# Perceiver block: small loads on ScalarE's queue, another order of splits, context transposes and first head steps

### Which function is being tuned?

```python
def _L0_xattn_ref(x, latents, mask, g1, b1, g2, b2, Wq, Wkv, Wout):   # x: the context; latents: layer-normed x
    xn = layer_norm(x, g1, b1)
    ln_lat = layer_norm(latents, g2, b2)
    q = ln_lat @ Wq
    kv = jnp.concatenate([xn, ln_lat], axis=1) @ Wkv
    k, v = jnp.split(kv, 2, axis=-1)
    q, k, v = (to_heads(q), to_heads(k), to_heads(v))                 # 16 heads of 64
    weight = jnp.einsum('bhld,bhnd->bhln', q * scale, k * scale)
    weight = jnp.where(full_mask[:, None, None, :], weight, neg)      # the latents are always kept
    weight = softmax(weight)
    out = jnp.einsum('bhln,bhnd->bhld', weight, v)
    return out.transpose(0, 2, 1, 3).reshape(b, l, heads * dim_head) @ Wout
...
x = x + _L0_xattn_ref(ctx_1024, _layernorm(x), mask_BxS2_bk0, ...)
x = x + _L0_attn_ref(_layernorm(x), ...)      # cosine attention, then an MLP of 1,024
x = x + _L0_ffn_ref(_layernorm(x), ...)       # 8 experts, the best 2 of each token
```

### What was edited?

The small loads (norm weights, biases, gate) are issued by ScalarE instead of SyncE, and the context masks are loaded behind Wv. The second half of the latents' scale and bias is done by VectorE. The small transposes, which also bring the columns of the later norms, move from the middle of the queries into step 3. Each batch's context transposes follow one of the latents' projections; two of batch 0's key projections move from ahead of the steps into FILL. VectorE takes all norms ahead of the splits, and the low part of Wv goes from GpSimd to VectorE. GpSimd's memsets come ahead of its roots. In each step the weighted sum of values follows the transposes directly, ahead of the step's projections, where it stood between two of them. The first output projection is issued ahead of the last step's transposes. Lines that serve the other path, declarations and the cutting of helpers are left out here.

```diff
--- before.py
+++ after.py
 
-    G_COL, G_LAT, G_SMALL = 0, 1, 4
-    G_Q = (2, 3, 5, 6)
-    PRO_BANK = (0, 1, 2, 3, 6, 4, 5)
+    G_COL, G_LAT = 0, 1
+    G_Q = (2, 3, 4, 5)
+    PRO_BANK = (0, 1, 2, 3, 6, 7)
+    LAT_BANK = (1, 4)
+    TURN_BANK = (2, 3, 6, 7)
+    SMALL_STEP = 3
     PRO = len(PRO_BANK)
...
-    PROJ = [("k", "lat", g) for g in range(QUADS)] + [("k", 0, g) for g in range(QUADS)]
+    PROJ = [("k", "lat", g) for g in range(QUADS)] + [("k", 0, 0), ("k", 0, 1)]
+    AHEAD = len(PROJ)
     FILL = (
-        (("v", "lat", (0, 0)), ("v", 0, (0, 0)), ("v", 0, (1, 0))),
+        (("k", 0, 2), ("k", 0, 3), ("v", "lat", (0, 0))),
+        (("v", 0, (0, 0)), ("v", 0, (1, 0))),
         (("v", "lat", (0, 1)), ("v", 0, (0, 1))),
-        (("v", 0, (1, 1)), ("k", 1, 0)),
+        (("k", 1, 0), ("v", 0, (1, 1))),
         (("k", 1, 1), ("k", 1, 2)),
-        (("k", 1, 3), ("v", 1, (0, 0))),
-        (("v", 1, (1, 0)), ("v", 1, (0, 1))),
-        (("v", 1, (1, 1)), ("k", 2, 0)),
+        (("v", 1, (0, 0)), ("v", 1, (1, 0))),
+        (("k", 1, 3), ("v", 1, (0, 1))),
+        (("k", 2, 0), ("v", 1, (1, 1))),
         (("k", 2, 1), ("k", 2, 2)),
-        (("k", 2, 3), ("v", "lat", (1, 0))),
-        (("v", 2, (0, 0)), ("v", 2, (1, 0))),
-        (("v", "lat", (1, 1)), ("v", 2, (0, 1))),
-        (("v", 2, (1, 1)), ("k", 3, 0)),
+        (("v", "lat", (1, 0)), ("v", 2, (0, 0)), ("v", 2, (1, 0))),
+        (("k", 2, 3), ("v", 2, (0, 1))),
+        (("k", 3, 0), ("v", "lat", (1, 1)), ("v", 2, (1, 1))),
         (("k", 3, 1), ("k", 3, 2)),
-        (("k", 3, 3), ("v", 3, (0, 0))),
-        (("v", 3, (1, 0)), ("v", 3, (0, 1))),
+        (("v", 3, (0, 0)), ("v", 3, (1, 0))),
+        (("k", 3, 3), ("v", 3, (0, 1))),
         (("v", 3, (1, 1)),),
...
-            for at, name in ((0, "L0_xattn_g2"), (DT, "L0_xattn_b2")):
-                sp.dma_start(gb2_rows[at:at + DT, :], t[name].rearrange("(t p) -> t p", p=P)).then_inc(ld_cols2, 16)
...
-            sp.dma_start(vec_rows[V_EB1:V_MB1, :], t["L0_ffn_b1"].rearrange("e (t p) -> (e t) p", p=P)).then_inc(ld_vec, 16)
-            for at, name in ((V_MB1, "L0_attn_b1"), (V_LN1W, "L0_attn_ln1_w"), (V_LN1B, "L0_attn_ln1_b"),
-                             (V_LN2W, "L0_attn_ln2_w"), (V_LN2B, "L0_attn_ln2_b"), (V_G1, "L0_xattn_g1"),
-                             (V_B1, "L0_xattn_b1")):
-                n = t[name].shape[0] // P
-                sp.dma_start(vec_rows[at:at + n, :], t[name].rearrange("(t p) -> t p", p=P)).then_inc(ld_vec, 16)
-            for at, name in ((0, "L0_attn_W_Q"), (NH, "L0_attn_W_K")):
-                sp.dma_start(qkg_rows[at:at + NH, :], t[name].rearrange("i d a -> i (d a)")).then_inc(ld_qkg, 16)
-            sp.dma_start(qkg_rows[2 * NH:NQKG, :], t["L0_ffn_w_gate"]).then_inc(ld_qkg, 16)
...
             sp.wait_ge(plan_ready, 1)
-            starts = [sp.value_load(plan[0:1, b:b + 1], min_val=0, max_val=N - WINDOW) for b in range(B)]
             with sp.If(sp.value_load(plan[0:1, B:B + 1], min_val=0, max_val=1) == 1):
-                load_context(keys, ST, mask_u8, starts)
+                starts = []
+                for b in range(B):
+                    starts.append(sp.value_load(plan[0:1, b:b + 1], min_val=0, max_val=N - WINDOW))
+                    load_tokens(keys, b, ST, starts[b])
                 load_values_weight()
+                for b in range(B):
+                    load_mask(mask_u8, b, ST, starts[b])
                 load_outputs_weight()
...
-                root(0)
-                root(1)
-                high_keys(0)
-                root(2)
-                high_keys(1)
-                root(3)
-
-                pool.wait_ge(pro_act, PRO)
...
                 pool.sem_inc(pad_ready, 1)
+                for b in range(B):
+                    root(b)
+                high_keys(0)
+                high_keys(1)
                 pool.wait_ge(ld_mask, 16 * B)
...
                 high_keys(2)
                 high_keys(3)
-                for n in range(2):
-                    half = slice(n * INNER // 2, (n + 1) * INNER // 2)
-                    pool.wait_ge(wv_high, n + 1)
-                    pool.tensor_tensor(Wv_low[:, :, half], Wv[:, :, half], Wv_high[:, :, half], ALU.subtract).then_inc(wv_low, 1)
...
-            pe.wait_ge(ld_cols2, 32)
-            pe.transpose(bank[PRO_BANK[G_COL]][:, 0:2 * DT], gb2_rows[:], ident[0:2 * DT, 0:2 * DT]).then_inc(pro_done, 1)
+            pe.wait_ge(ld_cols2, 64)
+            pe.transpose(bank[PRO_BANK[G_COL]][:, 0:4 * DT], gb_rows[:], ident[0:4 * DT, 0:4 * DT]).then_inc(pro_done, 1)
             pe.wait_ge(z_lat_ready, 1)
             for d in range(DT):
                 for tt in range(TT):
-                    last = pe.transpose(bank[PRO_BANK[G_LAT]][:, d * TOK + tt * P:d * TOK + (tt + 1) * P],
+                    last = pe.transpose(bank[LAT_BANK[d]][:, tt * P:(tt + 1) * P],
                                         z_lat[:, tt, d * P:(d + 1) * P], ident[:])
...
             pe.wait_ge(pro_act, G_LAT + 1)
-            queries(0)
-            queries(1)
-            pe.wait_ge(ld_vec, 16 * 8)
-            pe.wait_ge(ld_qkg, 16 * 3)
-            for d in range(DT):
-                pe.transpose(bank[PRO_BANK[G_SMALL]][:, d * NQKG:(d + 1) * NQKG], qkg_rows[:, d * P:(d + 1) * P], ident[0:NQKG, 0:NQKG])
-            pe.transpose(bank[PRO_BANK[G_SMALL]][:, P:P + NV], vec_rows[:], ident[0:NV, 0:NV]).then_inc(pro_done, 1)
-            queries(2)
-            queries(3)
+            pe.wait_ge(lat_half, 1)
+            for n in range(QUADS):
+                queries(n)
+
+            def turn_small():
+                pe.wait_ge(ld_vec, 16 * 6)
+                pe.wait_ge(ld_qkg, 16 * 3)
+                for d in range(DT):
+                    pe.transpose(bank[7][:, d * NQKG:(d + 1) * NQKG], qkg_rows[:, d * P:(d + 1) * P], ident[0:NQKG, 0:NQKG])
+                pe.transpose(bank[7][:, P:P + NV], vec_rows[:], ident[0:NV, 0:NV]).then_inc(small_turned, 1)
...
                     pe.wait_ge(ctx_z, b + 1)
+                    pe.wait_ge(pro_act, G_Q[b] + 1)
                     for d in range(DT):
                         for j in range(ST):
-                            last = pe.transpose(bank[b][:, (d * ST + j) * P:(d * ST + j + 1) * P], keys[:, b, j, d * P:(d + 1) * P], ident[:])
+                            last = pe.transpose(bank[TURN_BANK[b]][:, (d * ST + j) * P:(d * ST + j + 1) * P], keys[:, b, j, d * P:(d + 1) * P], ident[:])
                     last.then_inc(xt_done, 1)
...
                     here = bank[4 + n % 2]
-                    if n == 0:
-                        pe.wait_ge(pro_act, PRO)
...
                     if q == 0:
-                        pe.wait_ge(x_split, B + 1)
+                        pe.wait_ge(pro_act, PRO)
                     else:
...
                     if q == 0:
                         pe.wait_ge(pad_ready, 1)
+                        pe.wait_ge(xt_affine, 2)
...
-                n = QUADS
-                for c in range(n):
-                    project(c)
-                turn_context(0)
-                for c in range(n, 2 * n):
-                    project(c)
-                    if c - n < B - 1:
-                        turn_context(c - n + 1)
-                n *= 2
+                for b in range(B):
+                    project(b)
+                    turn_context(b)
+                for n in range(QUADS, AHEAD):
+                    project(n)
+                n = AHEAD
                 for q in range(STEPS):
                     scores(q)
                     if q >= 1:
                         turn_probs(q - 1)
-                    for m, _ in enumerate(FILL[q]):
+                    if q >= 2:
+                        attend(q - 2)
+                    if q == SMALL_STEP:
+                        pe.wait_ge(xt_affine, B)
+                        turn_small()
+                    for _ in FILL[q]:
                         project(n)
                         n += 1
-                        if m == 0 and q >= 2:
-                            attend(q - 2)
+                pe.wait_ge(ld_wout, 16)
+                pe.wait_ge(attn_ready, 2)
+                pe.wait_ge(s_evac, 2 * STEPS)
+                output_projection(0)
                 turn_probs(STEPS - 1)
                 attend(STEPS - 2)
-                pe.wait_ge(ld_wout, 16)
-                pe.wait_ge(attn_ready, 2)
-                output_projection(0)
                 attend(STEPS - 1)
                 pe.wait_ge(attn_ready, B)
                 output_projection(1)
...
+            for at, name in ((C_G2, "L0_xattn_g2"), (C_B2, "L0_xattn_b2"), (C_G1, "L0_xattn_g1"), (C_B1, "L0_xattn_b1")):
+                act.dma_start(gb_rows[at:at + DT, :], t[name].rearrange("(t p) -> t p", p=P)).then_inc(ld_cols2, 16)
+            act.dma_start(vec_rows[V_EB1:V_MB1, :], t["L0_ffn_b1"].rearrange("e (t p) -> (e t) p", p=P)).then_inc(ld_vec, 16)
```

(135 more changed lines are left out.)

### What did one profiled run look like?

How to read it: one execution, slowest core, us unless ns; L and a number is a source line. 1 busy time by engine, 2 the same in 40 slices (tenths; PEclk the granted TensorE clock), 3 DMA queues, 4 the chain that set the end, 5 groups by cost and what they waited for, 6 DMA issues and landing times.

```text
span 269.0 us, 5131 instructions
## 1 busy us (share of the span) xinstructions
PE 241.4 (90%) x1920; PEld 204.6 (76%) x1920; DVE 138.6 (52%) x368; ACT 109.2 (41%) x248; POOL 61.2 (23%) x90
## 2 busy tenths in 40 slices
PE   1799654999999999898889959999999999999994
PEld 0579642777768777775776559799998999999993
DVE  4451336663562476235523898421346767766651
ACT  2243651114423332332105000346853785766850
POOL 3230368263344334433312000141100000000000
PEclk9999985899999999999999997999999999999998
DMA  5677000000000000029405131345007587768401
GB/s 160 222 234 256 2 1 1 0 2 1 2 2 0 2 0 4 0 66 251 155 9 158 15 141 30 128 155 160 0 7 259 205 264 216 266 219 289 156 1 44
DMA packets 20861, 27.48 MB, mean 102 GB/s; under 512 B 5464, under 2 KB 16480, under 8 KB 20832
## 3 DMA queue, kind: packets, MB, share of 16 engines
q1 hardware_dynamic: 20832, 27.10, 31.5%
HBM read 26.84 MB, written 0.26 MB: 101 GB/s over the span
## 4 chain that ended last, share of the span: by engine, by line
PE 81%; DVE 9%; issue 3%; POOL 3%; ACT 2%; DMA 1%; DVEq 0%; SPq 0%; POOLq 0%
PE bank L712 11%; PE bank L703 10%; PE bank L1061 9%; PE bank L1111 8%; PE bank L757 5%; PE bank L740 4%; PE bank L727 4%; PE bank L654 4%; PE bank L1004 3%; PE bank L671 3%; PE bank L1031 3%; DVE kv L1700 3%; PE bank L1038 3%; PE bank L1011 3%; PE bank L1092 2%
## 5 line engine op out<-in xcount | busy, mean ns | idle before, releaser
L573 POOL TENSOR_SCALAR p_sb<-p_sb,rrec 128x320 f32<-128x320 f32 x32 | 34.3, 1083 | 51.5 <-DVE rrec L1532 51.5
L1229 ACT ACTIVATE p_sb<-s_sb,nmax_s 128x320 f32<-128x320 f32 x32 | 17.7, 555 | 44.8 <-DVE nmax_s L1518 44.8
L1061 PE MATMUL bank<-xg,eW 128*128 128x128 f32 x224 | 26.3, 275 | 0.0
L1061 PEld LDWEIGHTS bank<-xg,eW 128*128 128x128 f32 x224 | 25.6, 192 | 0.3 <-DVE spread L1796 0.3
L1518 DVE CUSTOM_DVE_ANT_0 s_sb<-bank,neg_mask 128x320 f32<-128x320 f32 x32 | 14.4, 488 | 20.2 <-PE bank L727 20.1
L1386 ACT ACTIVATE hT<-bank,vec_cols 128x128 f32<-128x128 f32 x56 | 18.4, 364 | 13.7 <-PE bank L1061 12.0
L703 PE MATMUL bank<-xT_high,Wk_high 128*128 128x256 f32 x80 | 17.6, 302 | 3.4 <-issue 2.7
L1543 DVE COPY v_ctx<-bank 128x512 f32<-128x512 f32 x16 | 11.1, 692 | 17.6 <-PE bank L712 17.6
L1816 DVE TENSOR_TENSOR eW_low<-eW,eW_high 128x2048 fp32r<-128x2048 f32 x7 | 16.0, 2292 | 6.6 <-ACT eW_high L1394 6.6
L1219 ACT ACTIVATE kT<-bank 128x512 f32<-128x512 f32 x16 | 9.6, 598 | 19.6 <-PE bank L703 19.6
L727 PE MATMUL bank<-kT,qT 64*64 64x320 f32 x128 | 12.9, 474 | 5.0 <-DVE xT_low L1494 4.3
(11 more groups left out here) (216 smaller groups left out, 491.9 us busy)
## 6 DMA issues: line engine op xcount, KB each, us to landing
eW<-in_L_ffn_W SPq DMA_DIRECT2D x16, 1024.0 KB, 5.3
aW<-in_L_attn_W SPq DMA_DIRECT2D x2, 1024.0 KB, 5.3
Wq<-in_L_xattn_Wq SPq DMA_DIRECT2D x2, 512.0 KB, 5.3
Wk<-in_L_xattn_Wkv SPq DMA_DIRECT2D x2, 512.0 KB, 6.4
keys<-in_ctx SPq DMA_DIRECT2D x4, 256.0 KB, 3.1
Wv<-in_L_xattn_Wkv SPq DMA_DIRECT2D x1, 1024.0 KB, 6.9
Wout<-in_L_xattn_Wout SPq DMA_DIRECT2D x1, 1024.0 KB, 8.8
aWV<-in_L_attn_W_V SPq DMA_DIRECT2D x2, 512.0 KB, 5.6
```

The source lines that it names most:

```text
L573: pool.tensor_scalar(here, here, rrec[:, j:j + 1], None, ALU.mult).then_inc(p_scaled, 1)
L1061: last = pe.matmul(bank[f % 4][:, 0:tokens], eW1[k][:, d, f * P:(f + 1) * P], tokens_in[:, d, :], start=(d == 0), stop=(d == DT - 1))
L1229: act.activation(p_sb[:, b % 2, j, data_cols(b)], s_sb[:, j, :], ACT.Exp, bias=nmax_s[:, j:j + 1], scale=-1.0, accum_out=rsum[:, n:n + 1]) ...
```

### How long did it take before?

| | us |
|---|---|
| median of 3 runs | 270.02 (269.86 to 270.68) |
| the profiled execution | 270.78 |
| its span | 269.0 |
| TensorE busy, share of the span | 241.4, 90% |
| VectorE | 138.6, 52% |
| ScalarE | 109.2, 41% |
| GpSimd | 61.2, 23% |

### Did it help?

The kernel now needs 5.8% less time.

| | before | after |
|---|---|---|
| median, us | 270.35 (269.86 to 270.82, 4 runs) | 254.67 (253.29 to 255.69, 4 runs) |
| ratio, 95% interval | | 0.9417 (0.9355 to 0.9479) |
| span of the profiled execution, us | 269.0 | 254.0 |
| first scores start at, us | 43.90 | 29.92 |
| last step's scores start at, us | 126.81 | 112.22 |

The kernel is 15.7 us faster.

The account below looks back on a forecast made before the run. The prediction took TensorE as the bound, fed worst between queries and first steps: 9.8 us of waits, 2.6 of clock and 2.3 in the steps sum to 14.7, less 1.7 of new waits leaves 13.0, so 257.0 us, range 254 to 261.

Parts of the forecast that it names:

- The four waits ahead of the first scores: TensorE, queries to first scores: waits of 4.3, 2.7, 2.1 and 0.7 us would go, 9.8 us.
- The two key projections moved into the steps: Two key projections move behind the first scores; the work is still done, so no gain was counted.
- The lowered clock behind the waits: Behind the waits, granted clock 0.58 for 8 us, TensorE busy 6.1 us; some 2.6 us of that counted as gain.
- One change of matmul form fewer: In the steps, one change costs 0.09 us each way; one fewer saves 0.18 us, in 13 steps 2.3 us.
- About 1.7 us of new waits: VectorE takes over Wv's low part in the same chain; about 1.7 us of new waits expected, subtracted from the gain.

### Why the prediction came out right, and which steps of it were wrong

The main cause is the order in which the context's work stands in two in-order queues. With two reorderings alone in the kernel before (context transposes behind the latents' key projections on TensorE, all norms ahead of the splits on VectorE, with ScalarE's and GpSimd's order to match) the kernel took 256.96 us in place of 270.31, 13.35 of the 15.7 us. The times hold a clock that differs between runs late in the kernel; up to the second output projection, ahead of that, these reorderings gained 12.7 of 15.6 us, of which 0.8 us lie in the queries, which they don't touch. So some 12 us are theirs. Undone one at a time in the changed kernel, the transposes' place cost 10.3 us (264.99) and the norms' order 6.3 us (260.99); up to the second output projection it was 8.0 and 3.8 us. They are links of one chain: where either is late, the low parts are late, and all that stands behind them.

- **The four waits ahead of the first scores, 9.8 us, would go.** Right: 4.3, 2.7, 2.1 and 0.7 us are gone from the trace, and the first scores start at 29.92 in place of 43.90 us. The two key projections moved into the steps, 3.07 us where they stood together, are not gained, as the prediction had it.
- **The lowered clock behind the waits, 2.6 us, would come back.** Right: the window with a granted clock of 0.58 now has 1.00. The first step of before, three value projections and the scores, took 7.25 us; the same instructions took 5.10 us in the kernel with the two reorderings alone, at a granted clock of 1.00. So 2.15 us were lost there. The key projection ahead of it was slow too, 2.10 against 1.68 us, but it ran ahead of the 4.3 us wait for VectorE, and so cost nothing more.
- **One change of matmul form fewer would save 0.18 us in each of 13 steps, 2.3 us.** This step failed. A step with a key and a value projection took 5.37 us before and takes 5.36 us now, and with the weighted sum put back between the projections the kernel took 255.35 us, no more than the changed one's 255.7 us at like clock; its trace lost 0.4 us over all the steps. The two ends of the dropped change do cost what the prediction said: 0.09 us into the weighted sum, and 0.10 us out of it (0.33 in place of 0.23 us from start to start). But it did not ask what the new neighbours cost each other: the transposes take 0.63 us up to a projection but 0.80 us up to the weighted sum, 0.17 us more. The weighted sum uses 64 columns of the array, the transposes and projections 128. The Trainium skill, page "TensorEngine Tiling (Array Packing)", section "Key Properties", states that changing the tiling mode drains TensorE. By that rule a step has four such changes in either order, as transposes and projections share a mode (64*64 scores, 128*128, 128*64 weighted sum, 128*128, next scores), and the 5.36 against 5.37 us agree. That a drain is what fills the 0.17 us no run here isolates.
- **About 1.7 us of new waits would be left over, on VectorE's chain.** Wrong: no new wait stands between the queries and the output projections. VectorE does two more halves of Wv's low part, 1.2 to 1.4 us each, where TensorE isn't waiting for it.
- **Not in the sum:** two waits within the steps, 0.9 and 0.7 us, are gone; as they stay with the two reorderings alone and stay away with the weighted sum put back, the new list of projections is the likely cause. The second output projection follows the last step's scores after 10.59 in place of 11.61 us; 0.7 us of that were TensorE's waits for GpSimd's scaling, which the first output projection now covers. The latents' projection starts 1.4 us earlier, of which 0.7 had been counted.

So the time came out near in part by luck. The 2.3 us that the steps didn't give and the 1.7 us of waits that didn't come nearly cancel, and some 3.3 us of gains had not been counted: 13.0 us foretold, 15.7 us measured, 0.7 us inside the end of the range at 254 us.

The small loads on ScalarE's queue, the first part of the change, do nothing that can be measured: with them back on SyncE the context loads went out 2 us later, and the kernel took 253.0 us (252.2 to 255.1), no more than the changed kernel's 253.3 to 255.7. TensorE transposes the first batch at 20.4 to 20.7 us in both, and by then the context is there.

### What carries over to other kernels?

Where an engine waits for work that passes over four engines, look in each queue at what stands ahead of the instruction that others wait for: moving transposes and norms ahead of things that wait, with no instruction removed, was worth some 12 of 270 us here. A cost of changing from one form of instruction to the next is a property of the pair: price the new neighbours too, from a place in the trace where they already stand side by side. And when a queue's work is undone or moved, follow it to what stands behind it in program order, not only to what depends on it: when the transposes were put late again, 2 to 4 us were expected and 10.3 us measured, and the largest part of the difference was a 4.1 us wait behind a read that stood in line.

### What did the runs show of the hardware?

The granted clock can fall after TensorE has stood, but a wait of the same length can also leave it as it was. In the profiled execution after, TensorE is busy 0.68 of 3 us at 143 to 146 us, standing 2.79 us for the tile `kv` that VectorE writes for the self-attention, and the granted clock of the next 3 us is 0.59 (windows of the changed kernel, columns as above):

```profile
143.00:146.00 3.00, 0.68 (x3) 0.68 (x4) 3.00 (x5) 0.23 (x1) 0.00 (x0) 0.84 0.00 0
146.00:149.00 3.00, 3.00 (x18) 3.00 (x18) 2.84 (x5) 0.00 (x0) 0.00 (x0) 0.59 0.00 0
149.00:152.00 3.00, 3.00 (x23) 2.82 (x22) 2.54 (x4) 0.00 (x0) 0.00 (x0) 1.00 0.06 11
```

In the trace of the kernel with the two orders alone, whose mean clock is 1.00, TensorE stands 2.78 us for the same tile (145.0 to 147.8 us), and the clock stays:

```profile
145.00:150.00 5.00, 2.22 (x20) 2.22 (x20) 5.00 (x8) 0.66 (x2) 0.00 (x0) 1.00 0.01 3
150.00:165.00 15.00, 14.88 (x92) 12.95 (x91) 8.72 (x15) 5.50 (x13) 4.09 (x6) 1.00 0.30 76
```

There the 32 matmuls behind the wait take 3.84 us in place of 5.32 us, and from the second output projection to the end it is 129.3 in place of 131.2 us. Two of the changed kernel's four runs had a mean clock of 1.00 and were 2.0 to 2.4 us shorter than the others; that they lack just this fall is likely, but there is no trace of them to show it. The Trainium skill, page "TensorE: Matmul & The Clock Gate", section "What's actually happening", gives the clock two levels, 1.2 and 2.4 GHz. The key projection that took 2.70 us at a granted clock of 0.50, and 1.43 us at 1.00, agrees with the two.

VectorE's subtractions are slow beside GpSimd's. A low part of the context took 0.69 us alone and 2.88 us beside GpSimd's low part of Wv; the timeline of the kernel with the two orders alone:

```profile
29.07 0.69 DVE L1486 TENSOR_TENSOR xT_low<-xt,xT_high 128x512 fp32r<-128x512 f32 x1 [2.82 <-POOL xT_high L539]
...
30.30 5.19 POOL L564 TENSOR_TENSOR Wv_low<-Wv,Wv_high 128x1024 fp32r<-128x1024 f32 x2
30.37 2.88 DVE L1486 TENSOR_TENSOR xT_low<-xt,xT_high 128x512 fp32r<-128x512 f32 x1 [0.60 <-POOL xT_high L539]
```

There the slow one ends at 33.25 us, just ahead of the first scores. In the kernel before, the last two low parts took 3.81 us in this company, where two alone take 1.38 us, right ahead of the first scores; so an estimated 2.4 us of the 4.3 us wait there were this:

```profile
39.94 3.81 DVE L1494 TENSOR_TENSOR xT_low<-xt,xT_high 128x512 fp32r<-128x512 f32 x2 [2.91 <-POOL xT_high L539]
```

Taking Wv's low part to VectorE removes the company; it was not tried alone. The Trainium skill, page "GPSIMD Engine Reference", section "Specifications", states that GpSimd shares its SBUF interfaces with VectorE, with contention when a VectorE instruction has two inputs in SBUF. These rows agree.
